# Window attention on eight cores: the softmax in another order, with the scores made twice

## What was changed

The softmax goes another way through the engines. ScalarE now writes the untransposed position term (`pos_rows`, a new constant) into `s_ps`, broadcast over the four windows, before the score matmuls are added; the first two chunks alone still get it from TensorE. VectorE takes the maxima from `s_ps` as before, but then writes only position minus maximum to `diff`, from `pos_rows` and `smax`, both in SBUF. TensorE transposes `diff` into `t_ps` and adds the transposed scores there, which it makes a second time with q and k exchanged. ScalarE's exp reads `t_ps` and writes `probT`, so the separate copy is gone. `s_ps` is free once the maximum is taken, where it was free after the subtraction; TensorE turns chunk u-2 before it makes the scores of chunk u+1; the next q and k are loaded after the last turned scores, where it was after the last scores. The DMA scratch space is made smaller.

```diff
@@ -197,6 +197,7 @@
     order = np.array([wy * WIN + s * G + g for g in range(G) for s in range(S) for wy in range(WIN)])
     pos = a["pos_emb"][0][:, order][:, :, order].reshape(2, 2, TOK, TOK)
     out["pos"] = pos.transpose(0, 3, 1, 2).reshape(P, P)
+    out["pos_rows"] = out["pos"].T
     for name in ("amp_w", "amp_b", "pha_w", "pha_b"):
         main = np.repeat(np.repeat(a[name].reshape(4, 4).T[:, None], KX, 1).reshape(P, 4), H, 1)
         out[name] = np.concatenate([main, np.tile(a[name], (P, 1))], 1)
@@ -207,7 +208,7 @@
     "ident": ("ident",),
     "first": ("neg_mean_of", "avg_of", "qk_scale", "b_qk", "blocks", "wqk"),
     "weights": ("conv",),
-    "middle": ("pick", "sel", "fh", "wv", "b_v", "v_ones", "pos", "fh32", "fw", "even_head", "odd_head", "low_rows", "high_rows"),
+    "middle": ("pick", "sel", "fh", "wv", "b_v", "v_ones", "pos", "pos_rows", "fh32", "fw", "even_head", "odd_head", "low_rows", "high_rows"),
     "last": ("wa", "b_out", "re_rows", "im_rows", "amp_w", "amp_b", "pha_w", "pha_b", "inv_w", "inv_h", "wx"),
 }
 
@@ -308,7 +309,7 @@
         x2 = sb("x2", [P, T * H])
 
         smax = sb("smax", [P, 2, 2 * R])
-        prob = sb("prob", [P, RING, BANK])
+        diff = sb("diff", [P, RING, BANK])
         probT = sb("probT", [P, 2, BANK])
         att_even = sb("att_even", [P, GRP * TOK])
         att_u = sb("att_u", [P, CH * TOK])
@@ -333,7 +334,7 @@
             qk_done qkf_ready part1_ready rest_ready part2_ready part3_ready blocks_ready first0_out first1_out first2_out blocks0_out blocks1_out blocks2_out even_rows_in odd_rows_in sel_done xw_ready v_done v_ready
             z_done zs_ready z32_ready u_done us_ready f_done cos_ready ri_ready turns_ready ss_ready amp_ready den_ready
             rec_ready quo_ready atan_ready arg_ready trig_ready g_ready p_done p_ready y_done x2_ready
-            s_done diff_ready prob_ready tr_done probT_ready pv_done even_ready au_ready att_ready att_done
+            pos_laid s_done max_ready diff_ready tr_done probT_ready pv_done even_ready au_ready att_ready att_done
             out_ready out_stored mid_in conv_in""".split()
         sm = {n: sem(n) for n in names}
         xin_in = [sm["even_xin_in"], sm["odd_xin_in"]]
@@ -349,9 +350,13 @@
             if not isinstance(count, int) or count > 0:
                 eng.wait_ge(sm[name], count)
 
+        def laid(i, u):
+
+            return (i, u) not in ((0, 0), (0, 1))
+
         def landing(i):
 
-            return prob[:, 0:2, :].rearrange("p b x -> p (b x)") if i == 1 else xin
+            return diff[:, 0:2, :].rearrange("p b x -> p (b x)") if i == 1 else xin
 
         def front_bank(i, s):
 
@@ -429,7 +434,7 @@
 
                 i, first, end = PIECES[n]
                 if i >= 2:
-                    sp.wait_ge(sm["s_done"], CH * (i - 1))
+                    sp.wait_ge(sm["tr_done"], CH * (i - 1))
                 if n == 2:
                     sp.wait_ge(rows_in[1], READ)
                 if n >= 2:
@@ -628,21 +633,26 @@
                 for n in pieces(i):
                     if PIECES[n][1] == u:
                         pe.wait_ge(rows_in[n % 2], READ * (n // 2 + 1))
-                free(pe, "diff_ready", CH * i + u - 1)
                 o = s_ps[u % 2]
-                for r in range(R):
-                    mm(o[:, r * P:(r + 1) * P], pos_turned, cs["ident"][:, :], is_transpose=True, start=r == 0, stop=False, skip_group_check=True)
+                if laid(i, u):
+                    pe.wait_ge(sm["pos_laid"], CH * i + u - 1)
+                else:
+                    for r in range(R):
+                        mm(o[:, r * P:(r + 1) * P], pos_turned, cs["ident"][:, :], is_transpose=True, start=r == 0, stop=False, skip_group_check=True)
                 for r in range(R):
                     qs, ks = (qk_op[i % 2][:, r, o_, u].rearrange("p h i -> p (h i)") for o_ in range(2))
                     last = mm(o[:, r * P:(r + 1) * P], qs, ks, start=False, stop=r == R - 1, skip_group_check=True)
                 last.then_inc(sm["s_done"], 1)
 
-            def turn_probs(i, u):
-
-                pe.wait_ge(sm["prob_ready"], CH * i + u + 1)
+            def turned_scores(i, u):
+
+                pe.wait_ge(sm["diff_ready"], CH * i + u + 1)
                 take_bank(("t", 0), "probT_ready", CH * i + u + 1)
                 for r in range(R):
-                    last = nc.tensor.transpose(t_ps[:, r * P:(r + 1) * P], prob[:, u % RING, r * P:(r + 1) * P], cs["ident"][:, :])
+                    mm(t_ps[:, r * P:(r + 1) * P], diff[:, u % RING, r * P:(r + 1) * P], cs["ident"][:, :], is_transpose=True, start=r == 0, stop=False, skip_group_check=True)
+                for r in range(R):
+                    qs, ks = (qk_op[i % 2][:, r, o_, u].rearrange("p h i -> p (h i)") for o_ in range(2))
+                    last = mm(t_ps[:, r * P:(r + 1) * P], ks, qs, start=False, stop=r == R - 1, skip_group_check=True)
                 last.then_inc(sm["tr_done"], 1)
 
             def weigh(i, u):
@@ -756,10 +766,10 @@
                 for u in range(CH):
                     for step in first.get(u, []):
                         step()
+                    for i, v in behind(u - TURN_LAG, prev, cur):
+                        turned_scores(i, v)
                     for i, v in ahead(u + 1, cur, nxt):
                         scores(i, v)
-                    for i, v in behind(u - TURN_LAG, prev, cur):
-                        turn_probs(i, v)
                     for step in side.get(u, []):
                         step()
                     for i, v in behind(u - TURN_LAG - 1, prev, cur):
@@ -872,16 +882,17 @@
                     act.wait_ge(sm["y_done"], 2 * i + n + 1)
                     a(x2[:, n * 4 * H:(n + 1) * 4 * H], A[n][:, 0:4 * H], ACT.Abs).then_inc(sm["x2_ready"], 1)
 
+            def lay_pos(i, u):
+
+                free(act, "max_ready", CH * i + u - 1)
+                a(s_ps[u % 2][:, :].rearrange("p (r x) -> p r x", r=R), cs["pos_rows"][:, :].unsqueeze(1).to_broadcast([P, R, P]),
+                  ACT.Copy).then_inc(sm["pos_laid"], 1)
+
             def exps(i, u):
-
-                act.wait_ge(sm["diff_ready"], CH * i + u + 1)
-                a(prob[:, u % RING, :], prob[:, u % RING, :], ACT.Exp).then_inc(sm["prob_ready"], 1)
-
-            def take_turned(i, u):
 
                 act.wait_ge(sm["tr_done"], CH * i + u + 1)
                 free(act, "pv_done", CH * i + u - 1)
-                a(probT[:, u % 2, :], t_ps[:, :], ACT.Copy).then_inc(sm["probT_ready"], 1)
+                a(probT[:, u % 2, :], t_ps[:, :], ACT.Exp).then_inc(sm["probT_ready"], 1)
 
             def take_values(i, half):
 
@@ -944,17 +955,18 @@
                 run(side, at(11, 14, 14), nxt, lambda: amplitude(nxt))
                 run(side, 15, nxt, lambda: take_values(nxt, 0))
                 for u in range(CH):
+                    for i, v in ahead(u + 1, cur, nxt):
+                        if laid(i, v):
+                            lay_pos(i, v)
                     for step in first.get(u, []):
                         step()
-                    if u % GRP == GRP - 1:
-                        for i, v in behind(u - TURN_LAG - 2, prev, cur):
+                    for i, v in behind(u - TURN_LAG - 2, prev, cur):
+                        if v % GRP == GRP - 1:
                             even_heads(i, v // GRP)
-                    for i, v in behind(u, prev, cur):
+                    for i, v in behind(u - TURN_LAG, prev, cur):
                         exps(i, v)
                     for step in side.get(u, []):
                         step()
-                    for i, v in behind(u - TURN_LAG, prev, cur):
-                        take_turned(i, v)
                     for step in last.get(u, []):
                         step()
 
@@ -1269,17 +1281,15 @@
 
                 dve.wait_ge(sm["s_done"], CH * i + u + 1)
                 seg = s_ps[u % 2][:, :].rearrange("p (a j) -> p a j", j=TOK)
-                st.did(v_.tensor_reduce(smax[:, u % 2, :], seg, AX.X, ALU.max))
-                return st.n
-
-            def less_max(i, u, found):
-
-                dve.wait_ge(sm["dve_step"], found)
-                b = u % 2
-                seg = s_ps[b][:, :].rearrange("p (a j) -> p a j", j=TOK)
+                v_.tensor_reduce(smax[:, u % 2, :], seg, AX.X, ALU.max).then_inc(sm["max_ready"], 1)
+
+            def less_max(i, u):
+
+                dve.wait_ge(sm["max_ready"], CH * i + u + 1)
                 free(dve, "tr_done", CH * i + u - RING + 1)
-                v_.tensor_tensor(prob[:, u % RING, :].rearrange("p (a j) -> p a j", j=TOK), seg,
-                                 smax[:, b, :].unsqueeze(2).to_broadcast([P, 2 * R, TOK]), ALU.subtract).then_inc(sm["diff_ready"], 1)
+                v_.tensor_tensor(diff[:, u % RING, :].rearrange("p (r h j) -> p r h j", r=R, h=2),
```

(12 more changed lines are left out.)

## What the kernel has to compute

```python
x = x + conv3x3(sign(group_norm(x)), sign(w))            # binary convolution
y = group_norm(x)
# channels 0-15: attention inside windows of 8 x 8 pixels, 4 heads of 4 channels
qkv = einsum('bnc,dc->bnd', windows(y[..., :16]), w_qkv) + b_qkv
sim = einsum('bhic,bhjc->bhij', q * 4 ** -0.5, k) + pos_emb   # 64 x 64 for each head
attn = softmax(sim, axis=-1)
x1 = einsum('bhij,bhjc->bhic', attn, v)
# channels 16-31: amplitude and phase of the 2-D spectrum scaled, abs of the inverse transform
x2 = spectrum_mixer(y[..., 16:])
x = x + concat(x1, x2) @ proj_w.T + proj_b
```

## The kernel as it stood

| | before |
|---|---|
| median of 3 timed runs | 252.78 us (252.05 to 252.83) |
| profiled execution: its own time, span of its slowest core | 254.2 us, 252.4 us |
| TensorE busy (matmul) | 224.3 us, 89% |
| VectorE busy | 193.2 us, 77% |
| ScalarE busy | 163.3 us, 65% |
| GpSimd busy | 101.9 us, 40% |
| mean granted TensorE clock, 8 cores | 0.968 to 0.986 |

### One profiled run, no edit

One profiled execution on the slowest core, in us unless ns is written; L12 is line 12 of the kernel. 1 busy time (PEld: TensorE's weight loads), 2 busy tenths in 40 slices (PEclk: granted clock), 3 DMA queues, 4 the chain that ended last, 5 costly groups with the idle time before them and its releaser, 6 DMA issues.

```text
span 252.4 us, 5767 instructions; the slowest of 8 cores (247.5 to 252.4 us)
## 1 busy us (share of the span) xinstructions
PE 224.3 (89%) x2219; PEld 167.5 (66%) x2219; DVE 193.2 (77%) x367; ACT 163.3 (65%) x293; POOL 101.9 (40%) x164
## 2 busy tenths in 40 slices
PE   5688795975999999999999998899998999999891
PEld 1433473664677788778658887678776967877671
DVE  1053797796678899999858999997768779777862
ACT  2246741679677959874935899729759877856400
POOL 0000145788527435592450645854913370520000
PEclk9999999798899999999999999999999679999999
DMA  4990288937994000203896001018990000003003
GB/s 96 224 311 17 65 240 167 236 130 218 233 217 86 0 3 3 84 4 134 216 224 179 0 3 60 27 70 235 217 232 1 3 1 3 3 0 87 0 0 86
DMA packets 11900, 25.97 MB, mean 103 GB/s; under 512 B 1376, under 2 KB 6880, under 8 KB 11744
## 3 DMA queue, kind: packets, MB, share of 16 engines
q1 hardware_dynamic: 11264, 25.13, 39.3%
q10 hardware_dynamic: 608, 0.46, 0.8%
HBM read 17.19 MB, written 8.39 MB: 101 GB/s over the span
## 4 chain that ended last, share of the span: by engine, by line
PE 56%; DVE 14%; ACT 11%; issue 6%; POOL 1%; ACTq 1%; DMA 1%; DVEq 0%; POOLq 0%
PE s_ps L634 9%; PE t_ps L645 9%; PE o_ps L656 6%; PE a_ps L540 5%; PE s_ps L637 4%; PE a_ps L579 3%; PE a_ps L612 3%; ACT probT L884 3%; PE a_ps L613 3%; DVE smax L1272 2%; PE m_ps L594 2%; PE a_ps L678 2%; PE a_ps L621 2%; DVE prob L1281 2%; ACT prob L878 1%
## 5 line engine op out<-in xcount | busy, mean ns | idle before, releaser
L878 ACT ACTIVATE prob<-prob 128x512 f32<-128x512 f32 x64 | 40.4, 630 | 21.4 <-DVE prob L1281 20.9
L1272 DVE TENSOR_REDUCE smax<-s_ps 128x8 f32<-128x512 f32 x64 | 43.4, 678 | 12.8 <-PE s_ps L637 12.7
L884 ACT ACTIVATE probT<-t_ps 128x512 f32<-128x512 f32 x64 | 37.8, 591 | 15.6 <-PE t_ps L645 15.1
L645 PE MATMUL t_ps<-c_ident,prob 128*128 128x128 f32 x256 | 40.0, 280 | 7.9 <-ACT probT L884 7.8
L1281 DVE TENSOR_TENSOR prob<-s_ps,smax 128x512 f32<-128x512 f32 x64 | 44.2, 691 | 2.2
L634 PE MATMUL s_ps<-c_ident,c_middle 128*128 128x128 f32 x256 | 42.1, 288 | 1.9 <-DMA qk_op<-qk_rows 1.7
L634 PEld LDWEIGHTS s_ps<-c_ident,c_middle 128*128 128x128 f32 x256 | 29.1, 147 | 11.9 <-issue 8.8
L645 PEld LDWEIGHTS t_ps<-c_ident,prob 128*128 128x128 f32 x256 | 27.8, 144 | 9.9 <-issue 5.1
L656 PE MATMUL o_ps<-probT,v_op 128*32 128x128 f32 x512 | 27.7, 289 | 0.3 <-ACT probT L884 0.3
L637 PE MATMUL s_ps<-qk_op 96*128 96x128 bf16 x256 | 25.5, 223 | 0.0
L637 PEld LDWEIGHTS s_ps<-qk_op 96*128 96x128 bf16 x256 | 20.4, 100 | 0.9
(11 more groups left out here) (154 smaller groups left out, 445.5 us busy)
## 6 DMA issues: line engine op xcount, KB each, us to landing
qk_op<-qk_rows SPq DMA_DIRECT2D x24, 256.0 KB, 9.4
qk_rows<-qk_blocks SPq DMA_DIRECT2D x9, 512.0 KB, 3.0
qk_op<-qk_rows SPq DMA_DIRECT2D x6, 512.0 KB, 8.2
out<-out_sb SPq DMA_DIRECT2D x8, 256.0 KB, 7.2
xin<-x SPq DMA_DIRECT2D x6, 256.0 KB, 9.7
qk_op<-qk_rows SPq DMA_DIRECT2D x8, 192.0 KB, 6.8
qk_rows<-qk_blocks SPq DMA_DIRECT2D x3, 384.0 KB, 5.5
c_last<-in_last SPq DMA_DIRECT2D x1, 1105.0 KB, 13.6
```

The costliest lines, as they stand in the source:

```text
L645: last = nc.tensor.transpose(t_ps[:, r * P:(r + 1) * P], prob[:, u % RING, r * P:(r + 1) * P], cs["ident"][:, :])
L878: a(prob[:, u % RING, :], prob[:, u % RING, :], ACT.Exp).then_inc(sm["prob_ready"], 1)
L884: a(probT[:, u % 2, :], t_ps[:, :], ACT.Copy).then_inc(sm["probT_ready"], 1)
L1272: st.did(v_.tensor_reduce(smax[:, u % 2, :], seg, AX.X, ALU.max))
```

## Timing with the edit

Change in run time: +3.2%.

| | before | after |
|---|---|---|
| median | 252.81 us (252.05 to 254.67) | 261.22 us (261.03 to 261.73) |
| profiled execution: own time, span of its slowest core | 254.2, 252.4 us | 261.4, 259.6 us |
| TensorE busy | 224.3 us | 215.3 us |
| VectorE busy | 193.2 us | 201.6 us |
| ScalarE busy | 163.3 us | 159.5 us |

The kernel is slower: ratio after to before 1.0325, 95% interval 1.0267 to 1.0383, or 8.4 us.

What follows compares the result with a forecast made beforehand. TensorE was taken as the bound from 100 to 150 us, VectorE after the change; about 4 us from three full turns plus 1 to 2 us from 200 to 235 us made -5.5: 247.3 us, 8 in 10 between 239.5 and 254.5.

Steps and rivals of the forecast that it cites:

- TensorE does 16 us less work: TensorE loses fp32 position transposes (42.1 us), gains second bf16 score matmuls (25.5 us): 16 us less over 62 of 64 chunks.
- The subtraction waits for GpSimd: VectorE's subtraction, both operands now in SBUF, takes 0.25 us more on average beside GpSimd, 16 us more over 64.
- ScalarE's swap costs about nothing: On ScalarE a 512-wide position write replaces a 512-wide copy, the exp now moving data out of PSUM: about zero.
- Each chunk gets shorter by what TensorE saves: TensorE's saving is about 4 us of each 50; with VectorE then the bound, each full turn gains 1 to 1.5 us.
- The half microsecond: The new order takes one step out of each chunk's latency, worth half a microsecond once, at the end.
- The way to be slower that the prediction named: GpSimd holds up nearly every subtraction by 0.5 us, 32 us in all, both chains waiting: 258 us; chance of slower 0.19.

## Looking back

### Why the prediction was wrong

The forecast was 247.3 us, a gain of 5.5 us; measured were 261.2 us, a loss of 8.4 us.

**The main cause.** VectorE's subtraction took its large operand from PSUM before and takes it from SBUF now. It then waits for what GpSimd's running instruction has left (a mean of 879 ns against 691, single ones up to 2.18 us), and GpSimd's instructions take longer too (busy 114.2 us against 101.9). In the kernel before, with that one operand moved and nothing else, the time went from 253.7 to 260.4 us (ratio 1.0265, 1.0192 to 1.0338); in the changed kernel, with the operand back in PSUM and the position write waiting for the subtraction, from 261.2 to 256.7 us (ratio to before 1.0325 and 1.0106). That is most of the loss of 8.4 us, shown from both sides. Whether VectorE's delays or those of GpSimd's own chain weigh more in it was not separated. The Trainium skill, page "SBUF — State Buffer", section "Who interferes with whom", adds that a VectorE instruction with at most one SBUF input, outside its two-port modes, does not contend with GpSimd. The runs agree: with one operand in PSUM all 64 subtractions took 690 to 694 ns, half of them beside GpSimd's work.

**TensorE does 16 us less work: right in direction, too large.** Of TensorE's rows 42.1 us for the position transposes go, for 62 of 64 chunks, and 25.5 us for the second scores come, for all 64; the sum took 62/64 of both. Rightly it is 42.1 x 62/64 - 25.5 = 15.3 us. On the pages TensorE's busy time fell by 9.0 us (224.3 to 215.3). Part of the difference is the clock: with the busy time at the lower clock counted half, the median core went from 217 to 205 us, 12 us less (an estimate from the traces). In the stretch from 100 to 150 us the fall was 4.8 us (49.17 to 44.41), where about 4 us was forecast. TensorE's work did shrink; the time did not follow.

**The subtraction waits for GpSimd: seen, priced a little too high, turned into time wrongly.** The prediction expected 0.25 us more a piece and 16 us in all; measured were 0.19 us and 12 us. It then added these to VectorE's busy time (44.4 + 4 = 48 us of 50), took the larger of two engines' totals as the bound, and so still found a gain. This is the step that failed. The runs showed in its place that the delays pass through the handovers into the time: moved alone, the operand cost 6.7 us. VectorE's busy time in the 50 us was 44.9 us after the change, not 48, so VectorE did not become the bound by its total. That a maximum which comes 1.5 us late leaves TensorE a gap wherever it has nothing else queued is the reading of one place in the trace (near 55 us), not a sum over all of them. The delay of GpSimd's own instructions, 12.3 us in all, had no term in the prediction's sum.

**ScalarE's swap costs about nothing: wrong.** By busy time it was so (163.3 to 159.5 us). But the exchanged operation stands elsewhere in the order: a copy that only the matmuls with the values needed became a write that TensorE needs before it can make scores. TensorE waited 11.9 us for it on core 0. Taking away the longest such wait (5.2 us, by moving an arctangent) changed nothing, 261.9 us, as VectorE was late there anyway. Writing the position of 9 more chunks with TensorE gained nothing certain while the subtraction was slow (260.4 us, ratio 1.0241 with an interval that overlaps that of the changed kernel) and 4.0 us once it was not (256.7 to 252.7 us, with the subtraction's operand back in PSUM).

**Each chunk gets shorter by what TensorE saves: wrong for chunks without other work.** The prediction did not look at the round trip of the single bank `t_ps`. Turned differences, turned scores, exp and the handovers make 1.63 us from one chunk to the next, against 1.61 before, for 27 chunks on a core. With the operand back in PSUM and 9 more positions written by TensorE the kernel was only level with before (252.7 us, ratio 0.9950); with the second set of scores left out as well, the distance was 1.41 us and the time 246.5 us (ratio 0.9736, 0.9658 to 0.9815).

**The clock: not foreseen.** The granted clock fell where TensorE had stood still: on core 0 it was busy for 2.04 of the 6 us from 48 to 54 us, and from 54 us on the clock was at its lower level, 1.2 GHz. Before, the clock was at that level for 13 us of the span (median of the cores); after the change for 29 us, with a stretch of 10 us that begins between 51 and 55 us on every core, and one of 14 us (10 us on one of them) after a gap of 1.4 us that ends between 194 and 197 us, on 7 of 8 cores. From 200 to 235 us the mean on the slowest core was 0.83, against 0.94 before. The moved operand costs time mostly without it: the kernel before with that operand moved lost 6.7 us at a mean clock of 0.97 and with 18 us at the lower level, 5 us more than before. In the changed kernel the lower level lasted 28 us with the operand back in PSUM, 27 us with 9 more positions written by TensorE, and 17 us with both. How much of the 8.4 us the clock makes was not isolated.

**What was not varied.** TensorE's new order (the turning ahead of the next scores) and the later loading of q and k were never put back alone. The half microsecond that the prediction expected from the shorter chain of a chunk was not isolated either.

The way to be slower that the prediction named, GpSimd holding up the subtractions and both chains waiting for each other, was the right one. It was tied to delays of 0.5 us a piece and a time of 258 us; the delays were 0.19 us on average and the time 261.2 us, with the waits for the position write and the single bank beside it.

### What to carry to other kernels

Before an operand moves from PSUM to SBUF, count VectorE's SBUF inputs: with two, beside a busy GpSimd, its duration is no longer a constant, and the delays can reach the time of the kernel though no engine's total says so: here 15 us of longer subtractions cost 6.7 us with nothing else changed. Do not compare totals of busy time to find the new bound; follow one chunk round each buffer that it needs (here the single PSUM bank, 1.63 us) and see what the saved work was standing in. The fastest version measured keeps the order "transpose first, exp on the way out of PSUM" and ScalarE's position write for 53 of 64 chunks, with the subtraction's operand left in PSUM and the scores made once: 246.5 us against 253.7, with the reference's softmax. What each of these parts brings alone was not measured.

### What the runs showed of the hardware that was not expected

- The wait costs both sides about alike: after the change the subtractions gained 12 us and GpSimd's instructions 12.3 us (15 and 12 in the kernel before with the operand moved), and both went back to within 0.1 us of before (GpSimd 101.8 against 101.9) when one operand came from PSUM again.
- The delay is inside the instruction's recorded duration, not in the idle time before it: VectorE's idle time before the subtractions was 2.2 us in all, before and after, while their mean went from 691 to 879 ns. A minimum and a median that agree with a maximum three times as long (691/693/2180) are its mark.
- The delay has a plain size: all 184 subtractions over 720 ns on the 8 cores started inside a GpSimd instruction, and each took the rest of it plus 0.53 to 0.56 us, where an undisturbed one takes 0.69 us. By the records the wait thus ends about 0.14 us ahead of the end of GpSimd's instruction.
